# A software-pipelined graph network on one Trainium2 core: three products over the graph placed at other steps of the period

**Trace summary.** One profiled execution on the slowest core, in us unless ns is written; L12 is line 12 of the kernel. 1 busy time (PEld: TensorE's weight loads), 2 busy tenths in 40 slices (PEclk: granted clock), 3 DMA queues, 4 the chain that ended last, 5 costly groups with the idle time before them and its releaser, 6 DMA issues.

```text
span 734.0 us, 11356 instructions
## 1 busy us (share of the span) xinstructions
PE 667.1 (91%) x3672; PEld 568.5 (77%) x3672; DVE 518.9 (71%) x1292; ACT 325.7 (44%) x692; POOL 88.3 (12%) x72
## 2 busy tenths in 40 slices
PE   7999889789999899998899899999899999999975
PEld 6678688677888778887789778888789888987434
DVE  6967757767776776776776676775675688787675
ACT  5555344434443435244443445334533454532825
POOL 5130110203010300202020300212020001000000
PEclk9999999989999999999999999999999999999997
DMA  8950000000000100000000100000000000001408
GB/s 317 359 141 1 1 1 0 1 1 0 1 1 1 44 14 1 1 31 29 0 0 0 56 2 0 0 29 29 1 0 1 1 1 1 1 0 56 173 1 229
DMA packets 26712, 28.06 MB, mean 38 GB/s; under 512 B 2480, under 2 KB 19632, under 8 KB 26672
## 3 DMA queue, kind: packets, MB, share of 16 engines
q1 hardware_dynamic: 26240, 27.36, 11.0%
q10 hardware_dynamic: 432, 0.20, 0.1%
HBM read 19.16 MB, written 8.39 MB: 38 GB/s over the span
## 4 chain that ended last, share of the span: by engine, by line
PE 51%; DVE 28%; issue 13%; ACT 5%; DVEq 1%; DMA 0%; POOL 0%; ACTq 0%; POOLq 0%
PE bank L1007 8%; PE bank L1068 7%; PE bank L1009 7%; PE bank L1008 7%; PE bank L1069 7%; PE bank L1083 6%; DVE rec L773 4%; DVE cell L762 3%; ACT cell_tanh L530 3%; PE bank L1035 2%; DVE cell L759 2%; ACT gate L525 2%; DVE gate L757 2%; DVE state_hi L620 1%; DVE stats L635 1%
## 5 line engine op out<-in xcount | busy, mean ns | idle before, releaser
L525 ACT ACTIVATE gate<-bank,bias 128x258 f32<-128x258 f32 (+1 forms) x392 | 173.0, 504 | 234.3 <-PE bank L1009 233.6
L1007 PE MATMUL bank<-state_hi,wih_hi 128*128 128x258 f32 (+1 forms) x392 | 126.0, 321 | 27.5 <-DVE state_lo L622 16.0
L1009 PE MATMUL bank<-state_hi,wih_lo 128*128 128x258 f32 (+1 forms) x392 | 118.8, 303 | 0.0
L1008 PE MATMUL bank<-state_lo,wih_hi 128*128 128x258 f32 (+1 forms) x392 | 118.7, 303 | 0.0
L1007 PEld LDWEIGHTS bank<-state_hi,wih_hi 128*128 128x128 f32 x392 | 74.7, 191 | 39.4 <-issue 19.9
L530 ACT ACTIVATE cell_tanh<-cell 128x258 f32<-128x258 f32 (+1 forms) x112 | 50.6, 452 | 107.9 <-DVE cell L762 85.7
L773 DVE TENSOR_TENSOR rec<-gate,cell_tanh 128x258 f32<-128x258 f32 (+1 forms) x104 | 56.4, 542 | 55.2 <-ACT cell_tanh L530 55.2
L1007 PE MATMUL bank<-rec_hi,whh_hi 128*128 128x258 f32 (+1 forms) x224 | 68.0, 303 | 12.0 <-DVE rec_lo L622 12.0
L757 DVE TENSOR_TENSOR gate<-gate 128x258 f32<-128x258 f32 (+1 forms) x56 | 29.0, 518 | 70.4 <-ACT gate L525 70.2
L1008 PEld LDWEIGHTS bank<-state_lo,wih_hi 128*128 128x128 f32 x392 | 75.0, 191 | 3.7 <-issue 1.7
L1009 PEld LDWEIGHTS bank<-state_hi,wih_lo 128*128 128x128 f32 x392 | 75.0, 191 | 0.0
(11 more groups left out here) (187 smaller groups left out, 1348.3 us busy)
## 6 DMA issues: line engine op xcount, KB each, us to landing
hidden_scratch<-hb SPq DMA_DIRECT2D x16, 256.0 KB, 2.0
hidden<-hidden_scratch SPq DMA_DIRECT2D x4, 1024.0 KB, 9.0
out_dram<-xa SPq DMA_DIRECT2D x16, 256.0 KB, 3.1
xa<-adj_t_dram SPq DMA_DIRECT2D x7, 512.0 KB, 9.1
xa<-x_dram SPq DMA_DIRECT2D x7, 512.0 KB, 7.0
rows_over_f<-adj_rows_dram SPq DMA_DIRECT2D x4, 512.0 KB, 9.1
gate<-adj_rows_dram SPq DMA_DIRECT2D x2, 512.0 KB, 15.2
xa<-x_dram SPq DMA_DIRECT2D x2, 256.0 KB, 3.8
```

Of the source, the lines that this page charges most:

```text
L525: act.activation(gate[:, q, st.own], gate_ps[q][:, 0:n], ACT.Tanh if q == CELL else ACT.Sigmoid, bias=bias[:, (st.p - 1) * GATES + q:(st.p ...
L1007: pe.matmul(bank, a_hi, b_hi, start=first, stop=False)
L1008: pe.matmul(bank, a_hi, b_lo, start=False, stop=False)
L1009: return pe.matmul(bank, a_lo, b_hi, start=False, stop=last)
```

**Timings so far.**

| what | value |
| --- | --- |
| time, median of 3 runs | 737.11 us (735.53 to 737.81) |
| profiled execution, its time and its span | 736.08 us, 734.0 us |
| granted TensorE clock, mean | 0.976 |
| TensorE matmul busy | 667.1 us (91%), 3672 matmuls |
| VectorE busy | 518.9 us (71%) |
| ScalarE busy | 325.7 us (44%) |
| GpSimd busy | 88.3 us (12%) |

**Task.**

```python
h = relu(layernorm(x))                                  # x: [8, 1024, 128]
h = relu(einsum('ts,bsh->bth', adj, h @ Wg0 + bg0))     # first convolution, linear0
h = relu(einsum('ts,bsh->bth', adj, h @ Wg1 + bg1))     # second convolution, linear1
for p in 1, 2, 3, 4:                                    # LSTM over windows of p nodes
    nw = T // p
    wins = h[:, :nw * p].reshape(B * nw, p, H)
    idx = arange(nw) * p + (p - 1)
    h[:, idx] = lstm_last(Wih[p-1], Whh[p-1], bih[p-1], bhh[p-1], wins).reshape(B, nw, H)
x = x + h
h = relu(layernorm(x))
agg = einsum('nm,bmd->bnd', A_hat, h)                   # A_hat: (adj + I), scaled by dinv on both sides
h = relu(batchnorm(agg.reshape(-1, D) @ W1.T + b1))     # 256 wide, "hidden"
x = x + batchnorm(h @ W2.T + b2)
```

**Patch.** In periods with a `back` graph, TensorE's other work is put in a new order. Before: first convolution at steps 0 to 3, aggregation at 6 to 8, second convolution at 9 to 12, the second linear product (`linear1`) after steps 12 and 13. After: aggregation at steps 0 to 3, nothing at 4 and 5, first convolution at 6 to 8, `linear0` and all four hidden products at 9, second convolution at 10 to 13; `linear1` of the graph comes at the start of the next period, between the two halves of the product ahead of step 0. VectorE's reading of it (`last_source`) and the first split of the states follow there too. The layernorm of `front` is done by GpSimd in its own period instead of in the one before, from graph 3 on, after `last_source` has written h2. The hidden products go to the two `acc` banks, the forget gate's bank and one small bank instead of the two small banks in turn. Periods without a `back` graph (1 and 2) are rearranged too.

The diff, cut to its core:

```diff
-        def hid_bank(n):
-            return small[n % 2]
+        def hid_bank(n, front):
+            return (small + small if front is None else acc + [gate_ps[FORGET], small[0]])[n]
...
-        def normalise_head(eng, g, which):
-            eng.wait_ge(ln_moments[which], g.count(1, 2 - which))
-            eng.tensor_tensor(veps[:, which, :], moments[:, which, :, 1], eps[:, :], ALU.add).then_inc(ln_veps[which], 1)
+        def centred(eng, g, which):
...
             def root(g, which):
+                pool.wait_ge(ln_moments[which], g.count(1, 2 - which))
+                pool.tensor_tensor(veps[:, which, :], moments[:, which, :, 1], eps[:, :], ALU.add).then_inc(ln_veps[which], 1)
                 pool.wait_ge(ln_veps[which], g.count(1, 2 - which))
                 pool.tensor_tensor(rstd[:, which, :], veps[:, which, :], minus_half[:, :], ALU.pow).then_inc(ln_rstd[which], 1)
             def layernorm(g, which):
-                normalise_head(pool, g, which)
                 root(g, which)
+                if which == 0 and (g.loop is not None or g.base >= AGGREGATED):
+                    pool.wait_ge(h2_set, g.count(NC, 0))
+                centred(pool, g, which)
                 if which == 0:
                     normalise_tail(pool, g)
...
+                if front is not None and (front.loop is not None or front.base >= AGGREGATED):
+                    layernorm(front, 0)
                 if ended is not None:
                     if ended.loop is None and ended.base == B - 1:
                         for c in range(NC):
...
                                                minus_half[:, 0:TPC], ALU.pow).then_inc(ln_rstd[1], 1)
                     else:
                         layernorm(ended, 1)
-                if coming is not None:
+                if coming is not None and coming.loop is None and coming.base < AGGREGATED:
                     layernorm(coming, 0)
...
             def stage(coming, front, lstm, ended, back, late):
...
                 for k in range(NS):
-                    if k == 13 and front is not None:
-                        convolution_copied(front, 1, 1)
                     if lstm is not None:
+                        if k == 0:
+                            convolution_copied(lstm, 1, 1)
                         gates(lstm, k)
                     if front is not None:
-                        if k in (2, 4):
-                            convolution_copied(front, 0, k // 2 - 1)
-                        if k == 11:
+                        if k == (2 if back is None else 7):
+                            convolution_copied(front, 0, 0)
+                        if k == (7 if back is None else 8):
+                            convolution_copied(front, 0, 1)
+                        if k == (11 if back is None else 11):
                             convolution_copied(front, 1, 0)
-                    if back is not None and k in ((8, 9) if front is None else (9, 11)):
-                        first = 0 if k == (8 if front is None else 9) else 2
-                        hidden(back, first)
-                        hidden(back, first + 1)
+                    if back is not None and k in ((8, 9) if front is None else (9, 10)):
+                        first = 2 * (k - (8 if front is None else 9))
+                        hidden(back, first, front)
+                        hidden(back, first + 1, front)
...
                 alone = lstm is None
                 for k in range(NS):
                     if lstm is not None:
+                        if k == 0:
+                            last_source(lstm, 0)
+                            last_source(lstm, 1)
+                            first_split(lstm)
                         cells(lstm, k)
-                    if k == NS - 1 and front is not None:
-                        last_source(front, 0)
-                    if lstm is not None:
                         states(lstm, k)
                     if k == 1 and ended is not None and not alone:
                         residual(ended, 0)
...
                         degrees()
                     if k == 7 and second:
                         inverse_roots()
-                    if k == 10 and second:
+                    if k == 9 and second:
                         inverse_root_row(0)
                         inverse_root_row(1)
                     if front is not None:
-                        if k == 4:
+                        if k == 2 and back is not None:
+                            norm_split(front)
+                        if k == 3 and back is not None:
+                            scaled_aggregate(back, 0)
+                        if k == 5 and back is not None:
+                            scaled_aggregate(back, 1)
+                        if k == (6 if back is None else 9):
                             source(front, 0)
-                        if k == 5 and ended is not None:
+                        if k == (2 if back is None else 6) and ended is not None:
                             ln_moments_of(ended, 1)
-                        if k == 6:
+                        if k == (8 if back is None else 9):
                             source(front, 1)
-                        if k == 7 and back is not None:
-                            scaled_aggregate(back, 0)
-                        if k == 8 and coming is not None:
+                        if k == (10 if back is None else 7) and coming is not None:
                             if second:
                                 dve.wait_ge(x_rest_in, 16 * (B - 2))
                             ln_moments_of(coming, 0)
-                        if k == 9:
-                            if back is not None:
-                                scaled_aggregate(back, 1)
-                            if ended is not None:
-                                features(ended, slice(0, NT), 1)
-                                features_lo(ended, slice(0, NT), 1)
-                        if k == 12:
-                            if back is not None:
-                                hidden_stats(back)
-                            if coming is not None:
-                                norm_split(coming)
-                        if k == 13:
-                            last_source(front, 1)
-                            first_split(front)
+                        if k == 10 and ended is not None:
+                            features(ended, slice(0, NT), 1)
+                        if k == 11 and ended is not None:
+                            features_lo(ended, slice(0, NT), 1)
+                        if k == 12 and back is not None:
+                            hidden_stats(back)
+                        if k == 13 and second:
+                            norm_split(coming)
                     elif lstm is not None:
...
+                    if k == P4 + 1 and q == FORGET:
+                        wait_past(pe, hid_set, g.count(4, 3 - 2 * 4))
...
                 pe.wait_ge(conv1_copied, g.count(NC, c + 1))
                 pe.wait_ge(y_summed, g.count(NC, c + 1))
-                wait_past(pe, hid_set, g.count(4, 3 + c - 3 * 4))
+                if c == 0:
+                    wait_past(pe, hid_set, g.count(4, 4 - 3 * 4))
...
-                linear1(Graph(0), 0)
-                linear1(Graph(0), 1)
...
                 c, m = n // 2, n % 2
                 pe.wait_ge(agg_split, g.count(NC, c + 1))
-                if front is not None and n < 2:
-                    pe.wait_ge(y_summed, front.count(NC, n + 1))
+                if front is None:
+                    wait_past(pe, hid_set, g.count(4, n - 1))
+                elif n < 2:
+                    pe.wait_ge(conv0_copied, front.count(NC, n + 1))
+                elif n == 2:
+                    pe.wait_ge(gate_read, g.count(NG, 2 * NG + gate_used(P4 - 1, FORGET)))
                 else:
-                    wait_past(pe, hid_set, g.count(4, n - 1))
-                product(hid_bank(n)[:, :], (w1_hi[:, m * P:(m + 1) * P], w1_lo[:, m * P:(m + 1) * P]),
+                    pe.wait_ge(y_summed, front.count(NC, 1))
+                product(hid_bank(n, front)[:, :], (w1_hi[:, m * P:(m + 1) * P], w1_lo[:, m * P:(m + 1) * P]),
                         (agg_hi[:, c * CH:(c + 1) * CH], agg_lo[:, c * CH:(c + 1) * CH])).then_inc(hid_ps, 1)
...
                 for k in range(NS):
-                    if k == 0:
-                        if front is not None:
-                            convolution_hi(front, 0, 0)
-                        elif back is not None:
-                            normalised_hi(back, 0, ended)
+                    if k == 0 and lstm is not None:
+                        for tiles in (FIRST_TILES, LAST_TILES):
+                            if back is not None:
+                                normalised_hi(back, 0, ended, tiles)
+                            elif front is not None:
+                                convolution_hi(front, 0, 0, tiles)
```

(112 more changed lines are left out.)

**Estimate beforehand.** TensorE was taken as the bound, with only its waits for VectorE to save: 3 to 4 us a period, 15 to 20 us over five full periods, none in the first two, giving 721 us, range 706 to 735.

**After the run.** Run time went up by 0.88%.

The change made the kernel slower: 744.4 us (median of 4 runs, 739.84 to 744.83) against 736.77 us (735.53 to 737.81). The ratio is 1.0088, 95% interval 1.0049 to 1.0127. The profiled execution took 739.84 us, with a span of 738.0 us (734.0 before), so its trace explains 4 us of the 7.6; a second profile of the changed kernel, with a span of 737.6 us, has the same shape. In the rows of the profile PE is TensorE, DVE VectorE, ACT ScalarE and POOL GpSimd.

The account below looks back on a forecast made before the run.

Parts of the forecast that it names:

- The first two periods I put at no change: Periods 1 and 2, before all roles are filled: the change was to cost or save nothing there.
- 3 to 4 us saved in each full period, 15 to 20 us in all: Five periods with all roles filled: of about 7.3 us of waits and slow clock each, 3 to 4 us saved.
- Step 11's wait nearly vanishes, with its slow matmuls: TensorE at step 11: wait of 2.24 us nearly gone, with some 1.6 us of half-speed matmuls after it.
- the three reasons given: For step 11: VectorE's long chain leaves step 9, step 10's delaying product avoids GpSimd's layernorm, four hidden products cover new sources.
- a delay of 1.71 us: VectorE's product meeting GpSimd's layernorm was said to delay step 10's recurrence by 1.71 us.
- Step 0's wait should halve: TensorE's wait of 1.34 us at step 0 was to halve.
- The rival that the forecast named: At step 0 GpSimd's layernorm holds VectorE's split over 1 us, wait exceeds 2 us, clock halves: 745 us; chance of slower 0.13.
- the overlap that the forecast counted on: Ahead of step 0: part of the aggregation product lies between linear1 and the step, covering part of the wait.
- The fourth hidden product waits about 1 us; step 7's and the residual's waits stay: Fourth hidden product, in a small bank, waits about 1 us for the source behind step 9; 1.34 and 0.81 us stay.

**Why the prediction was wrong.**

The forecast was 721 us, 16 less than before; the kernel took 744.4 us against 736.77. Its five full periods, the ones with an aggregation, did become shorter (399.4 us in all against 406.1), but the first of them began 9.4 us later. The main cause is the new order of period 1, which has no aggregation, and above all two products that run only there and spread the inverse roots of the degrees over the rows. The change moved them from step 9 to step 8, where the second must wait 3.61 us for VectorE to read the bank that it writes to. TensorE's convolution stands behind them, and the granted clock from step 7 to step 10 was 0.87 instead of 1.00. With these two products alone put back behind step 9 (and VectorE's copies of them behind step 10) the kernel took 737.13 us where the changed one beside it took 742.11, by ratios to before 1.0009 against 1.0093. In its one trace the wait is gone and steps 7 to 9 take 20.9 us instead of 25.7; that execution, the slowest of ten, lost the time again at a wait of 4.29 us at step 12, so the size of the gain is shown by the times alone. With all slices of periods 1 and 2 in their old order the kernel took 737.84 us (1.0022).

- **"The first two periods I put at no change."** This step failed, and it alone turned the sign: 9.4 us were lost before the first full period (200.7 us against 191.3 in the profiled runs), more than the 6.7 us that the full periods gained. The forecast counted only the five periods with an aggregation and gave the other two no cost, without a reason, though the diff rewrote them as well; the new place of the products could be read there, and the `source` that they wait for.
- **"3 to 4 us saved in each full period, 15 to 20 us in all."** The sign was right, the size too large: the five full periods went from 406.1 to 399.4 us, 1.3 us each. The four with a coming graph gained 1.8 us each (328.1 / 4 = 82.0 to 320.9 / 4 = 80.2), the fifth lost 0.5 (78.0 to 78.5). Without the loss ahead of them this gain would have given some 730 us, still 9 above the forecast.
- **"Step 11's wait nearly vanishes, with its slow matmuls."** Right. The wait of 2.24 to 2.50 us is gone, and the granted clock in a full period went from 0.98 to 0.99 or 1.00. Of the three reasons given, one was measured: with GpSimd's layernorm cut to one of eight tiles in the kernel before, the wait there fell to 0.97 us. The forecast read a delay of 1.71 us out of the row of the held product; that is its whole duration, of which 0.43 us are its own, so the delay was about 1.3 us.
- **"Step 0's wait should halve."** Wrong, 1.34 us became 1.89. The rival that the forecast named did occur: GpSimd's layernorm starts as VectorE splits the states, and the low half of a split took 2.13 us instead of 0.52. With that layernorm cut to one of eight tiles in the changed kernel the wait was 0.39 us, so the overlap that the forecast counted on was there. Nor was the collision a net loss: with the same cut the changed kernel's full periods shrank by 12.3 us, and those of the kernel before by 11.2 (the two kernels then took 729.9 and 723.9 us). The move put the collision at another step; it neither made it nor removed it.
- **"The fourth hidden product waits about 1 us; step 7's and the residual's waits stay."** The hidden product waits 0.60 us. Step 7's 1.34 us disappeared, and step 9 got a new wait of 1.25. By the traces both come from GpSimd's second layernorm: before, it held step 6's add for 1.95 us; now it starts later and holds step 8's cast for 1.92 us. The forecast did not see that this collision moves. The residual's 0.81 became 0.19 or 1.38.

What stays open: with periods 1 and 2 in the old order the first full period still began 6.4 us later than before (197.7 against 191.3 us). Of this, 1.45 us are lost ahead of period 1 at a wait for VectorE's split of the normalised input, 3.1 us between steps 7 and 10, where step 10 waits 4.57 us instead of 2.46 behind two VectorE instructions held by GpSimd, and 1.5 us in period 2, at whose end a wait of 1.7 us ahead of the next step 0 is new. None of these was undone by itself. Together they are about as large as the full periods' gain of 6.7 us, so that kernel is no faster than the one before. Putting GpSimd's root back between its two long operations gave 741.82 us (1.0075), which is not told apart from the changed kernel.

**What to carry to other kernels.**

When a schedule is rewritten, cost the fill periods and the special cases in them (here two products that run once) like the steady ones: a product moved one step ahead of its supplier stalls all that stands behind it in its engine's program, here for 3.61 us. Before a collision is blamed on a change, take the suspected work out of the old kernel as well; here it cost 12.3 us after and 11.2 before, and only the control showed that it was hardly any part of the difference. A marker that both traces have in every period finds the stretch that lost the time before any cause is sought. A single trace need not show a gain that the times show: here the one with the two products put back lost it again further on.

**What the runs showed of the hardware.**

VectorE instructions were held here by GpSimd's long operations over 128x1024. The low half of a split of 128x344 took 0.52 us alone and 2.13 us when GpSimd's subtract (1.90 us) had begun 0.14 us earlier; it ended 0.4 us after GpSimd did. A cast and a maximum of 0.34 us alone took 1.92 and 2.03 us, and a product of 0.52 us took 2.20. The Trainium skill, "SBUF — State Buffer", section "SBUF: two separate sides", says that a GpSimd instruction shares a port pair with a VectorE instruction in a two-port mode or with two inputs in SBUF: whichever starts first holds the pair for the whole instruction, and the other blocks entirely. The rows with two inputs agree with it; whether the cast and the maximum ran in such a mode, no run here shows. GpSimd's root over 128x8 is an exception in the recorded spans: within its 1.91 us a split with two inputs took its usual 0.52 us.

The clock makes the price of a wait vary from run to run. In two executions of the same changed kernel the stretch from step 7 to step 10 of period 1 had the same waits of 1.67 and 3.6 us; the granted clock was 0.87 in one and 0.77 in the other, and the stretch took 25.7 and 28.0 us. A 512-column product took 0.63 us at the lower of the two levels (1.2 GHz) and 0.39 us at the upper (2.4 GHz).
